# Two of eight experts: every row through every expert, or rows sorted by expert in 33 tiles

## The edit

Each row is written twice, by indirect transfers, to a buffer in device memory that is sorted by expert, with its place of return and its weight beside it. That buffer, 28416 rows of 520 bytes, is filled with blank rows first. The choice of experts is made in five groups of blocks, of which four run along with the attention; ScalarE and GpSimd now split the experts' weights, earlier in the attention. The expert stage takes 33 tiles of 256 sorted rows: SP reads a tile's first row from a table into a register and loads the tile, TensorE turns it, reads its expert from the table into a register and addresses the weights by it, VectorE scales the result by the row's weight, and GpSimd writes it with two indirect transfers to the row's place in a second buffer. At the end the two results of every row are read back and added. The code of the 33 tiles is unrolled. The core of the diff:

```diff
+SBUF_TILES = 4
+SLOT_TILES = 33
 @block.sync
+            sp.wait_ge(blank_ready, 3)
+            for r0 in range(0, per, per // 6):
+                sp.dma_start(slot_rows.rearrange("(p r) c -> p r c", p=P)[:, r0:r0 + per // 6, :],
+                             blank[:, :].bitcast(I32).unsqueeze(1).to_broadcast([P, per // 6, ROW // 2])).then_inc(blanked, 16)
...
-            for n, (b0, b1) in enumerate(STORED):
-                sp.wait_ge(acc_done, (NE - 2) * NB + 2 * b1)
-                sp.dma_start(out[:, 2 * b0:2 * b1, :], U[:, 2 * b0:2 * b1, :]).then_inc(stored, 16)
+            def load_slots(s):
+                k = s % SBUF_TILES
+                if s >= SBUF_TILES:
+                    sp.wait_ge(y_out[k], 32 * (s // SBUF_TILES))
+                row = sp.value_load(plan[0:1, 1, s:s + 1], min_val=0, max_val=SLOT_ROWS - BT)
+                sp.dma_start(Si[:, k, :, :], slot_rows[bass.ds(row, BT), :].rearrange("(t p) c -> p t c", t=2)
+                             ).then_inc(s_in[k], 16)
+            sp.wait_ge(plan_ready, 1)
+            sp.wait_ge(scattered, 16 * 4 * NB)
+            for s in range(SLOT_TILES):
+                load_slots(s)
+            for k in range(SBUF_TILES):
+                sp.wait_ge(y_out[k], 32 * len(range(k, SLOT_TILES, SBUF_TILES)))
+            for c, (t0, t1) in enumerate(FINAL):
+                for k in range(2):
+                    sp.dma_start(Yk[k][:, t0:t1, :], 
+                                 slot_outs[k * TP:(k + 1) * TP, :].rearrange("(p t) c -> p t c", p=P)[:, t0:t1, :]
+                                 ).then_inc(yk_in[c], 16)
+            for c, (t0, t1) in enumerate(FINAL):
+                sp.wait_ge(final, c + 1)
+                sp.dma_start(out[:, t0:t1, :], U[:, t0:t1, :]).then_inc(stored, 16)
 @block.gpsimd
+            def scatter_rows(g, t):
+                pool.wait_ge(slots_ready, g + 1)
+                pool.wait_ge(blanked, 16 * 6)
+                for k in range(2):
+                    pool.indirect_dma_start(slot_rows, bass.IndirectOffsetOnAxis(slot_of[:, t, k:k + 1], 0),
+                                            RSi[:, t - 2 * GROUPS[g][0], k, :], None,
+                                            bounds_check=SLOT_ROWS - 1, oob_is_err=False).then_inc(scattered, 16)
...
-                pool.tensor_tensor(hhl[u], hh_[u], hhh[u], ALU.subtract).then_inc(gated_low, 1)
+            for s in range(SLOT_TILES):
+                k = s % SBUF_TILES
+                pool.wait_ge(y_scaled, s + 1)
+                for t in range(2):
+                    pool.indirect_dma_start(slot_outs, bass.IndirectOffsetOnAxis(Si[:, k, t, C:C + 1], 0),
+                                            Y[k][:, t, :], None,
+                                            bounds_check=2 * TP - 1, oob_is_err=False).then_inc(y_out[k], 16)
 @block.scalar
+            def slots_turned(s):
+                act.wait_ge(ft_turned, s + 1)
+                wait(act, hid_done, s - 1)
+                act.activation(FT[s % 2], turned_slots(s), ACT.Copy).then_inc(ft_done, 1)
 @block.vector
+            def gated_rest(s):
+                dve.wait_ge(gated_high, s + 1)
+                wait(dve, y_done, s - 1)
+                dve.tensor_tensor(hhl[s % 2], hh_[s % 2], hhh[s % 2], ALU.subtract).then_inc(gated_low, 1)
+            def scaled_result(s):
+                k = s % SBUF_TILES
+                dve.wait_ge(y_done, s + 1)
+                if s >= SBUF_TILES:
+                    dve.wait_ge(y_out[k], 32 * (s // SBUF_TILES))
                 for t in range(2):
+                    ins = dve.tensor_scalar(Y[k][:, t, :], slot_result(s)[:, t * C:(t + 1) * C],
+                                            Sf[:, k, t, C + 1:C + 2], None, ALU.mult)
+                ins.then_inc(y_scaled, 1)
+            for s in range(SLOT_TILES):
+                if s + 2 < SLOT_TILES:
+                    gate(s + 2)
+                scaled_result(s)
+                if s + 2 < SLOT_TILES:
+                    gated_rest(s + 2)
+            for c, (t0, t1) in enumerate(FINAL):
+                dve.wait_ge(yk_in[c], 32)
+                link(dve.tensor_tensor(U[:, t0:t1, :], U[:, t0:t1, :], Yk[0][:, t0:t1, :], ALU.add))
+                dve.tensor_tensor(U[:, t0:t1, :], U[:, t0:t1, :], Yk[1][:, t0:t1, :], ALU.add).then_inc(final, 1)
 @block.tensor
+            def turn_slots(s):
+                k = s % SBUF_TILES
+                pe.wait_ge(s_in[k], 16 * (s // SBUF_TILES + 1))
+                wait(pe, ft_done, s)
+                for half in range(2):
+                    for t in range(2):
+                        ins = pe.transpose(turned_slots(s)[:, half, t * P:(t + 1) * P],
+                                           S[k][:, t, half * C:(half + 1) * C], ident16)
+                ins.then_inc(ft_turned, 1)
+            def hidden_rows(s):
+                pe.wait_ge(ft_done, s + 1)
+                wait(pe, gated, s - 1)
+                expert[s] = pe.value_load(plan[0:1, 0, s:s + 1], min_val=0, max_val=NE - 1)
...
-                            ins = pe.matmul(dst, wa[:, e * HW + c * P:e * HW + (c + 1) * P], fa[:, bass.ts(i, BT)],
+                            ins = pe.matmul(dst, wa[:, bass.ds(expert[s], 1), c * P:(c + 1) * P]
+                                            .rearrange("p a c -> p (a c)"), fa,
                                             start=(q == 0), stop=(q == len(parts) - 1))
...
+            for s in range(SLOT_TILES):
+                if s + 2 < SLOT_TILES:
+                    hidden_rows(s + 2)
+                if s + 3 < SLOT_TILES:
+                    turn_slots(s + 3)
+                expert_out(s)
```

More of the change, by code:

```diff
@@ L134, in graph_ffn_program, with cut_tab @@
         rev = tab[:, 2 * P + NH * P:2 * P + NH * P + NE]
+        at = 2 * P + NH * P + NE
+        def cut_tab(n, rows=1):
+            nonlocal at
+            at += n
+            return tab[0:rows, at - n:at]
+        region = cut_tab(NE, P)
+        up_to = cut_tab(NE * NE).rearrange("p (n k) -> p n k", n=NE)
+        tile_at = cut_tab(SLOT_TILES)
+        steps = cut_tab(NB)
         tab16 = sb("tab16", [P, tables16.shape[1]], F16)
@@ L278, in graph_ffn_program, with group_start, group_at, chosen_at @@
         AHEAD = 3
-        ROWS_FROM = 2
-        RING = 2
+        WEIGHTS_FROM = 4
+        def group_start(g):
+            b = GROUPS[g][1]
+            return tile_number(b, stats_slot(b)) + 1
+        def group_at(n):
+            for g in range(len(GROUPS) - 1):
+                d = n - group_start(g)
+                if 0 <= d <= chosen_at(g) + 4:
+                    return g, d
+            return None, None
+        def chosen_at(g):
+            return 2 * (GROUPS[g][1] - GROUPS[g][0]) + 3
+        def turned_at(g, d):
+            b = GROUPS[g][0] + (d - 3) // 2
+            return b if d >= 3 and d % 2 == 1 and b < GROUPS[g][1] else None
+        def routed_at(g, d):
+            b = GROUPS[g][0] + (d - 4) // 2
+            return b if d >= 4 and d % 2 == 0 and b < GROUPS[g][1] else None
+        def weight_of(n):
+            j = n - WEIGHTS_FROM - (10 if n >= WEIGHTS_FROM + 26 else 0)
+            if n < WEIGHTS_FROM or (WEIGHTS_FROM + 16 <= n < WEIGHTS_FROM + 26) or j >= 3 * NE:
+                return None
+            full, high, low = ((W1f, W1h, W1l), (W3f, W3h, W3l), (W2f, W2h, W2l))[j // NE]
+            at = j % NE * HW
+            return j, full[:, at:at + HW], high[:, at:at + HW], low[:, at:at + HW]
         def rows(v, n):
@@ L451, in _, with low_half, place_rows @@
[L451 to L455, removed]
+            def low_half(j):
+                n = WEIGHTS_FROM + j + (10 if j >= 2 * NE else 0)
+                _, full, high, low = weight_of(n)
+                pool.wait_ge(w_high, j + 1)
+                pool.tensor_tensor(low, full, high, ALU.subtract).then_inc(w_halved, 1)
+            def place_rows(g):
+                b0, b1 = GROUPS[g]
+                wait(pool, scattered, 16 * 4 * b0)
+                pool.tensor_copy(RSi[:, 0:2 * (b1 - b0), :, C:C + 1], places[:, 2 * b0:2 * b1, :, :]).then_inc(f_step, 1)
@@ new lines, in f_rows @@
+            def f_rows(g, b):
+                t0 = 2 * b
+                s0 = t0 - 2 * GROUPS[g][0]
+                done = 5 * b + g + 1
+                pool.wait_ge(roots_ready, g + 1)
+                wait(pool, f_step, done)
+                pool.tensor_tensor(f_own, U[:, t0:t0 + 2, :],
+                                   stat[:, 3, t0:t0 + 2].unsqueeze(2).to_broadcast([P, 2, C]),
+                                   ALU.mult).then_inc(f_step, 1)
+                pool.wait_ge(f_step, done + 1)
+                pool.tensor_tensor(f_own, f_own, ln2_row.unsqueeze(1).to_broadcast([P, 2, C]),
+                                   ALU.mult).then_inc(f_step, 1)
+                pool.wait_ge(f_step, done + 2)
+                both = f_own.unsqueeze(2).to_broadcast([P, 2, 2, C])
+                pool.tensor_copy(RS[:, s0:s0 + 2, :, 0:C], both).then_inc(f_step, 1)
```

(334 more changed lines are left out.)

358 lines of the change are left out of this document (153 added, 205 removed).

## The program it belongs to

```python
x = x + y @ wo.T                                       # after the causal attention
flat = _rmsnorm(x, ln2_w).reshape(-1, Cx)
probs = jax.nn.softmax(flat @ router_w.T, axis=-1)     # 8 experts
tp, ti = jax.lax.top_k(probs, 2)
tp = tp / (jnp.sum(tp, axis=-1, keepdims=True) + 1e-09)
weights = jnp.sum(tp[..., None] * jax.nn.one_hot(ti, NE, dtype=flat.dtype), axis=1)
out = jnp.zeros_like(flat)
for e in range(NE):
    hh = jax.nn.silu(flat @ w1[e].T) * (flat @ w3[e].T)     # 341 hidden units, padded to 384
    out = out + weights[:, e:e + 1] * (hh @ w2[e].T)
return x + out.reshape(Bx, Tx, Cx)
```

## Where the time went without the edit

| stretch, us from the start | what runs | PE busy | DVE | ACT | POOL | granted TensorE clock |
|---|---|---|---|---|---|---|
| 560 to 700 | causal attention | 138.88 of 140 | 101.84 | 67.74 | 18.90 | 1.00 |
| 700 to 826 | attention, last blocks | 122.78 of 126 | 79.42 | 69.58 | 34.46 | 0.99 |
| 826 to 868 | attention's end, last rows normalized and routed | 24.14 of 42 | 22.08 | 14.22 | 14.98 | 0.76 |
| 868 to 890 | first pairs, choice of experts | 14.63 of 22 | 11.66 | 8.90 | 4.93 | 0.81 |
| 890 to 1192 | the other pairs | 299.12 of 302 | 148.77 | 165.87 | 166.10 | 1.00 |

### Its profile

One profiled execution on the slowest core, in us unless ns is written; L12 is line 12 of the kernel. 1 busy time (PEld: TensorE's weight loads), 2 busy tenths in 40 slices (PEclk: granted clock), 3 DMA queues, 4 the chain that ended last, 5 costly groups with the idle time before them and its releaser, 6 DMA issues.

```text
span 1194.6 us, 24210 instructions
## 1 busy us (share of the span) xinstructions
PE 1043.4 (87%) x8658; PEld 714.0 (60%) x8658; DVE 801.6 (67%) x1525; ACT 624.1 (52%) x906; POOL 385.0 (32%) x337
## 2 busy tenths in 40 slices
PE   3539999999957488999999999999479999999998
PEld 2428788787846233344333343323259999999997
DVE  5558999999969474677777767835554444444444
ACT  1328787877843223444444444565235555555554
POOL 3340221212126503122101100432325555555554
PEclk9769999999989788899999999999679999999999
DMA  8002354444501330000000000010000000000000
GB/s 336 0 0 116 124 222 154 192 185 161 225 5 40 73 123 1 1 1 1 1 1 1 1 1 1 1 53 1 0 1 0 0 1 0 1 0 0 1 31 26
DMA packets 11781, 62.10 MB, mean 52 GB/s; under 512 B 1216, under 2 KB 6208, under 8 KB 7872
## 3 DMA queue, kind: packets, MB, share of 16 engines
q1 hardware_dynamic: 11712, 61.19, 13.7%
HBM read 55.65 MB, written 1.70 MB: 48 GB/s over the span
## 4 chain that ended last, share of the span: by engine, by line
PE 68%; DVE 13%; issue 10%; POOL 4%; ACT 3%; DMA 0%; DVEq 0%; POOLq 0%; ACTq 0%; SPq 0%
PE ps L1223 17%; PE ps L1140 13%; PE ps L1234 8%; PE ps L1119 7%; PE ps L1087 6%; PE ps L1024 5%; PE ps L1037 4%; DVE U L699 3%; DVE cm L785 3%; PE ps L1002 2%; PE ps L1039 2%; POOL tmp L401 1%; PE ps L1151 1%; POOL half_bytes L405 1%; PE ps L1011 1%
## 5 line engine op out<-in xcount | busy, mean ns | idle before, releaser
L557 ACT ACTIVATE tmp<-ps 128x1024 f32<-128x1024 f32 (+1 forms) x182 | 180.6, 993 | 224.9 <-PE ps L1119 178.0
L785 DVE TENSOR_REDUCE cm<-ps 128x2 f32<-128x512 f32 (+1 forms) x364 | 225.0, 668 | 105.0 <-PE ps L1087 104.1
L1223 PE MATMUL ps<-adj_bytes 128*128 (+1 forms) x1872 | 224.9, 276 | 12.7 <-DVE tmp L920 6.9
L450 POOL TENSOR_TENSOR H<-tmp,H 128x768 f16<-128x768 f32 x104 | 171.0, 1645 | 152.6 <-ACT H L598 152.6
L920 DVE TENSOR_TENSOR tmp<-ps,tmp 128x768 f32<-128x768 f32 x104 | 99.6, 958 | 157.6 <-ACT tmp L593 157.6
L1223 PEld LDWEIGHTS ps<-adj_bytes 128*128 128x128 f16 x1872 | 180.7, 99 | 33.6 <-issue 7.1
L1140 PE MATMUL ps<-tmp,V 128*64 128x512 f32 (+1 forms) x728 | 195.2, 615 | 2.2 <-ACT tmp L557 1.9
L598 ACT ACTIVATE H<-tmp 128x768 f16<-128x768 f32 x104 | 87.7, 843 | 124.6 <-DVE tmp L920 124.6
L1037 PE MATMUL ps<-Qs,U 128*128 128x257 f16 x676 | 131.5, 275 | 18.3 <-DVE U L699 18.0
L1024 PE MATMUL ps<-half_bytes 128*128 128x256 f16 x1014 | 139.3, 275 | 1.4 <-DVE half_bytes L683 1.4
L699 DVE TENSOR_TENSOR U<-tmp,U 128x512 f16<-128x512 f32 x169 | 133.2, 788 | 0.0
(11 more groups left out here) (121 smaller groups left out, 1138.2 us busy)
## 6 DMA issues: line engine op xcount, KB each, us to landing
adj_bytes<-in_adj SPq DMA_DIRECT2D x26, 1664.0 KB, 10.1
half_bytes<-in_w SPq DMA_DIRECT2D x3, 1536.0 KB, 7.1
adj_bytes<-in_rope SPq DMA_DIRECT2D x1, 3328.0 KB, 10.6
Qs<-half_bytes SPq DMA_DIRECT2D x12, 144.0 KB, 2.9
X<-in_x SPq DMA_DIRECT2D x2, 448.0 KB, 4.7
out<-U SPq DMA_DIRECT2D x1, 896.0 KB, 3.6
Ks<-half_bytes SPq DMA_DIRECT2D x6, 144.0 KB, 2.6
X<-in_x SPq DMA_DIRECT2D x2, 384.0 KB, 4.6
```

The source lines that it names most:

```text
L450: pool.tensor_tensor(hhl[u], hh_[u], hhh[u], ALU.subtract).then_inc(gated_low, 1)
L557: act.activation(dst, pair, ACT.Exp, scale=SCALE).then_inc(e_ready, 1)
L785: dve.tensor_reduce(cm[:, t, 2 * g:2 * g + 2, j:j + 1].rearrange("p h j -> p (h j)"), row_bank(a_seen)[:, 0:2 * keys].rearrange("p (h k) - ...
L1223: ins = pe.matmul(dst, wa[:, e * HW + c * P:e * HW + (c + 1) * P], fa[:, bass.ts(i, BT)], start=(q == 0), stop=(q == len(parts) - 1))
```

## Measured

Change in run time: +7.9%.

The changed kernel takes 1292.37 us (median of 4 runs, 1289.46 to 1293.19) against 1196.33 us for the kernel before (4 runs): 1.0795 times as long, 95% interval 1.0773 to 1.0816, or 96 us more. TensorE executes 28% fewer matmul instructions (6268 for 8658), and the kernel is slower.

The account below looks back on a forecast made before the run. It took TensorE to bound the kernel before, and a loop of waits through four buffers after; first output near 910, then 29 x 9.5 = 276, 14, 5 and 20 sum to 1225 us, range 1150 to 1300.

Parts of the forecast that it names:

- TensorE bounds the kernel, and 211 us of matmuls leave the path: Expert stage: each of 104 expert-block pairs takes 2.97 us on TensorE; with 33 tiles left, 71 x 2.97 = 211 us go.
- The ring of 9.5 us: Expert stage: the load of tile s+4 waits for both writes of tile s; 9.5 us per tile likeliest, 29 times.
- 2.0 side by side, 4.0 one behind the other: Expert stage, a tile's two indirect writes from GpSimd: 2.0 us together if they overlap, 4.0 in sequence.
- The clock: Expert stage: TensorE idles for much of the loop and its clock may drop; 18 hidden matmuls took 4.02 us, later 1.96.
- The attention keeps its length within 10 us: Ahead of the expert loop: the attention's length changes by no more than 10 us, though the routing moves into it.
- First output near 910, where before it came at 891: Start of the expert stage: exposed last-group routing, last rows' writes and a first load put the first output near 910 us.
- Three quick tiles 14, the last writes 5, and rereading, adding and storing both results 20: Kernel's end, after the 29 rounds: three terms of 14, 5 and 20 us.
- The strongest way to the other side: Expert stage: writes overlap and land in 2.0 us, register read almost free; loop 7.2 us, time about 1158 us.

## Review

### Why the prediction had the cause and not the size

The prediction forecast a slower kernel for the right reason, a ring of waits through four buffers, but at 1225 us, a loss of 29; the loss is 96. Two of its steps failed: the attention, which was to keep its length within 10 us and ends 45.7 us later, and the ring's round, 10.85 us where 9.5 was forecast. The main cause of the slowdown is that ring: the 33 tiles pass one by one, 10.85 us apart, each waiting for a load that waits for the indirect writes of the tile before, and with eight buffers instead of four, nothing else changed, the kernel takes 1086.37 us instead of 1292.37; 191 us of that difference lie between the first tile's output and the last one's.

- "TensorE bounds the kernel, and 211 us of matmuls leave the path": right. With eight buffers the tiles run at about 4.3 us each at full clock, and the kernel takes 0.9068 of the time of the kernel before. The gain was there, and the ring took it back and more.
- The ring of 9.5 us: the mechanism was right, the term too small by 1.35 us, or 39 us over 29 rounds. Its parts, predicted and read from the trace: transposes 0.5 and 0.61, output matmuls 1.2 and 1.93, scaling 0.7 and 0.61, two writes "2.0 side by side, 4.0 one behind the other" and 3.90 (1.35 and 0.30 until the second is issued, then 2.24), load 2.0 and 2.16, register read and handovers 1.5 and 1.6. So the writes were near the upper bound, while the sum took something between the bounds, and the output matmuls were priced at full clock. The clock was named and not added: the granted clock was 0.71 in the loop, where TensorE was busy for 156 of 315 us, and 18 output matmuls took 1.93 us there, at the lower of the clock's two levels (granted 0.50), and 1.02 in the first tile behind the loop, at the higher (1.00). So the wait that idles TensorE here also goes with a longer share of TensorE in the ring.
- On the price of an indirect write no row of the kernel before spoke. The Trainium skill, page "DMA: Bandwidth & Descriptors", section "Anatomy of one DMA — SWDGE (gpsimd) path", gives about 2.0 us plus bytes/436e3 for a transfer from GpSimd, so an estimate by that page is 2.15 us for 128 rows of 512 bytes. The trace agrees nearly: in one round of the ring, 2.24 us from issue to landing for the second of the pair and 2.6 for the first. What it shows besides is that GpSimd is busy with the first for 1.35 us, and starts the second 1.65 us after it.
- "The attention keeps its length within 10 us": wrong, a miss as large as the ring's. It ends 45.7 us later. 18.7 us of that begin with a wait of ScalarE, 15.1 us, for the third expert weight, whose load stood on SP's queue behind the six fills with blank rows and landed 30.2 us after its issue; with that load put first and nothing else changed, it lands after 7.1 us and the kernel takes 1271.74 us, 20.6 less. The prediction's sum has no term for the fill or for what is queued behind it. The Trainium skill, page "Perfetto Trace Analysis", section "What 'DMA-bound' means", reads an issuing engine's unbroken row of transfer instructions as the building of descriptors and not as data movement. The trace does not bear that out here: the same load kept SP for 17.37 us behind the fills and for 0.33 us ahead of them, and of six equal fills the first kept it for 0.43 us and the others for 16.2 to 18.4, about the time that lay between their landings (16.6 to 17.3 us). So the length of an issue went with the transfers still under way.
- The rest of the lag behind the kernel before, 31.6 us up to the start of block 12 (the last block of 256 rows, counted from 0) and 4.7 given back in it, goes with the routing, most of which moved there from the last block and from behind the attention. By the trace TensorE was busy for 212 of 214 us in blocks 7 to 11, so the 15.0 us of added work there would lengthen the stage by as much, and 14.0 us of added idle time come on top; part of that ends with VectorE, which now does the small routing operations between its row maxima (TensorE's waits for those maxima came to 1.9 us in these blocks before, and to 9.8 now). The last block, which has no rows left to take maxima of, gave back only 4.7 us. This part was not tried in a run: that the routing is the cause is read from the traces, and how the idle time divides is open.
- "First output near 910, where before it came at 891": it came at 942.5, and the kernel before was read wrongly. What came there at 891.2 us is the third pair's output; the first came at 876.1, as TensorE's timeline of the kernel before shows:

```profile
876.09 1.18 PE L1234 MATMUL ps<-adj_bytes,H 128*128 128x128 f16 x18 [0.44 <-POOL H L450]
```

  From the attention's last scores to the first output it took 35.0 us before and takes 55.7 now, so the exposed routing, the last rows' writes and the first load add 20.7 us to the attention's 45.7. Against 891 the first output is 51 us later, where the forecast had 19.
- "Three quick tiles 14, the last writes 5, and rereading, adding and storing both results 20", 39 us together: 33.3, near enough. The last tile's output matmuls end 11.3 us after the ring's last round (1257.1 us), as TensorE's timeline of the kernel after shows, and 21.9 us come behind them:

```profile
1266.94 1.48 PE L1585 MATMUL ps<-adj_bytes,H 128*128 x18 [0.90 <-DVE Qs L1257]
```

- "The strongest way to the other side", a ring of 7.2 us if the two writes overlap and land in 2.0: they overlap by 1.0 us only, since GpSimd starts the second 1.65 us after the first, and land 3.90 us after the start of the first.

In sum: 942.5 to the first output, 314.6 for 29 rounds, 11.3 for the last three tiles and 21.9 behind them make the span of 1290.4 us, to the rounding. Of the 67 us that the forecast of 1225 lacks, the later first output brings 32, the ring 39, and the end gives back 6; the other 2 are what the measured time has beyond the span.

### What to carry to other kernels

When work becomes a chain of load, compute and write back through a ring of buffers, find the distance in tiles from a buffer's release to the first instruction in program order that needs its refill: here it was one tile with four buffers, two with five, five with eight, and the round of waits divided by that distance is about the pace, if it is above the engines' own. Price a load by when the transfers ahead of it on its queue will have landed, not by its own bytes, and ask which engine will stand still if it comes late. Work that moves into a stage where the bounding engine is 99% busy is not hidden, however idle the stage that it left.

### What the runs showed of the hardware

- Of six fills of 2405 KB in rows of 520 bytes, each partition repeating one blank row, the first kept the issuing engine for 0.43 us and the others for 16.2 to 18.4, and they landed 42.4 us after issue (the median). A load of 1536 KB kept that engine for 17.37 us and landed after 30.2 when it stood behind them, 0.33 and 7.1 when it went ahead of them.
- An indirect write of 128 rows of 512 bytes kept GpSimd for 1.35 us when it was first of a pair and 0.97 when it was second. From VectorE's end to GpSimd's start went 0.8 us.
- From the landing of a write that SP waits for to the issue of the load went 0.74 us, with a register read of 0.27 in it.
- At five buffers instead of four the granted clock of the loop rose from 0.71 to 0.95, with TensorE busy for 106 of 140 us in place of 156 of 315.
